# A graph network layer on one core: a list of 220 units, edge lines by one gather, and two row operations moved to VectorE

**Profiler page.** How to read it: one execution, slowest core, us unless ns; L and a number is a source line. 1 busy time by engine, 2 the same in 40 slices (tenths; PEclk the granted TensorE clock), 3 DMA queues, 4 the chain that set the end, 5 groups by cost and what they waited for, 6 DMA issues and landing times.

```text
span 2148.1 us, 36489 instructions
## 1 busy us (share of the span) xinstructions
PE 1794.9 (84%) x11523; PEld 1381.8 (64%) x11523; DVE 1543.1 (72%) x4743; ACT 1065.4 (50%) x2345; POOL 1290.5 (60%) x1340
## 2 busy tenths in 40 slices
PE   7728888889888888887788888888887759999997
PEld 6515555556665666565566666666655749998997
DVE  7854444447787878777788778888864858877886
ACT  2425444545554555555455545545532556555553
POOL 7325455657777777777777777777771022433341
PEclk9759999999999999999999999999997569999999
DMA  6243333323333333333333333333337432232220
GB/s 200 67 133 93 89 89 89 101 87 99 106 106 108 104 106 104 108 105 100 109 101 107 105 103 107 107 108 106 101 109 255 138 106 64 84 97 69 78 80 8
DMA packets 132442, 222.03 MB, mean 103 GB/s; under 512 B 33747, under 2 KB 93742, under 8 KB 132132
## 3 DMA queue, kind: packets, MB, share of 16 engines
q0 software_dynamic: 56352, 148.09, 24.3%
q1 hardware_dynamic: 61412, 61.18, 8.9%
q10 hardware_dynamic: 14496, 10.53, 1.5%
HBM read 188.71 MB, written 33.77 MB: 104 GB/s over the span
## 4 chain that ended last, share of the span: by engine, by line
PE 38%; POOL 32%; issue 12%; DVE 7%; ACT 2%; DMA 2%; DVEq 0%; ACTq 0%; POOLq 0%; SPq 0%
POOL ring L1312 28%; PE p_m L1419 5%; PE p_q L1498 4%; PE p_y L1693 4%; PE p_s L1693 4%; PE p_b L1679 3%; PE p_b L1409 3%; PE p_nd L1572 2%; PE p_nd L1574 2%; PE p_q L1604 2%; PE p_m L1679 2%; PE p_nd L1679 2%; POOL x1r L1320 2%; PE p_y L1503 2%; POOL x1r L1326 1%
## 5 line engine op out<-in xcount | busy, mean ns | idle before, releaser
L1312 POOL DMA_INDIRECT ring<-node_table,unit_src x976 | 957.8, 981 | 397.0 <-issue 285.1
L1835 ACT CAST adj<-p_b 128x392 f16<-128x392 f32 x608 | 294.4, 484 | 575.1 <-PE p_b L1409 573.9
L2057 DVE TENSOR_TENSOR one_src<-iota,codes 128x512 bf16<-128x512 bf16 x608 | 274.6, 452 | 354.2 <-PE p_b L1409 350.5
L1419 PE MATMUL p_m<-node_halves,adj 128*128 128x512 f16 x1862 | 504.8, 389 | 3.0 <-DVE rows_v L2084 2.2
L1572 PE MATMUL p_nd<-ring,unit_sel 128*128 128x256 f16 x976 | 236.3, 281 | 100.5 <-DMA ring<-node_table,unit_src 48.6
L1409 PE MATMUL p_b<-one_edge,one_src 128*128 128x98 bf16 x2432 | 316.1, 267 | 2.7 <-ACT adj L1835 1.2
L1409 PEld LDWEIGHTS p_b<-one_edge,one_src 128*128 128x128 bf16 x2432 | 239.3, 116 | 78.2 <-issue 11.3
L1419 PEld LDWEIGHTS p_m<-node_halves,adj 128*128 128x128 f16 x1862 | 186.3, 104 | 131.5 <-issue 25.7
L1574 PE MATMUL p_nd<-ring,unit_sel 128*128 128x256 f16 x976 | 236.9, 281 | 0.0
L2057 DVE TENSOR_TENSOR one_edge<-iota,codes 128x392 bf16<-128x392 bf16 x608 | 234.2, 385 | 0.0
L1572 PEld LDWEIGHTS p_nd<-ring,unit_sel 128*128 128x128 f16 x976 | 112.2, 115 | 160.9 <-issue 103.7
(11 more groups left out here) (385 smaller groups left out, 3924.9 us busy)
## 6 DMA issues: line engine op xcount, KB each, us to landing
ring<-node_table,unit_src POOLq DMA_INDIRECT x976
xin<-in_x SPq DMA_DIRECT2D x98, 128.0 KB, 2.8
w1raw<-in_w SPq DMA_DIRECT2D x8, 1024.0 KB, 5.3
w2raw<-in_w SPq DMA_DIRECT2D x8, 1024.0 KB, 6.7
res<-in_x SPq DMA_DIRECT2D x7, 896.0 KB, 10.5
mixed_rows<-rows_out_m SPq DMA_DIRECT2D x49, 128.0 KB, 2.4
res<-mixed_rows SPq DMA_DIRECT2D x7, 896.0 KB, 11.0
node_features<-res ACTq DMA_DIRECT2D x20, 256.0 KB, 2.6
```

What stands on the lines that cost most here:

```text
L1312: nc.gpsimd.indirect_dma_start(ring[:, i % RING, c, :], None, table, bass.IndirectOffsetOnAxis(unit_src[:, i, c:c + 1], 0)).then_inc(lande ...
L1419: mm = pe.matmul(p_m[:], adj[:, k % 2, h, :], node16[:, h, :], start=(h == 0), stop=(h == NBLK - 1))
L1835: nc.scalar.copy(adj[:, n // SPV % 2, :, n % SPV * 2 * IB:(n % SPV + 1) * 2 * IB] .rearrange("p h (u r) -> p h u r", r=2), p_b[n % 2][:, 0 ...
L2057: V.tensor_tensor(tile[:, n % ONER], iota4[:, 0:m, :], codes[:, q % 2, a, at:at + IB].rearrange("p (m u) -> p m u", m=1) .broadcast_to([P, ...
```

**Timings so far.**

| what | before |
|---|---|
| median of 3 runs | 2144.84 us (2141.27 to 2151.53) |
| the profiled execution: its own time, and its span | 2149.81 us, 2148.1 us |
| busy share TensorE, VectorE, ScalarE, GpSimd | 84%, 72%, 50%, 60% |
| chain that ended last, by engine | TensorE 38%, GpSimd 32%, issue 12%, VectorE 7% |
| its largest line | gathers of units (L1312) 28%; the two row operations (L1320, L1326) 2% and 1% |
| the 8 matmuls of a unit (L1572, L1574) | 281 ns each, 976 of each line |
| a VectorE operation on 128x256 f32 (L2185) | 422 ns |
| a unit's one-hot and its sum on VectorE (L2121, L2133) | 435 and 415 ns |
| first gather of edge lines for units (L1351) | at 131.1 us |

**Reference program.**

```python
xn = layernorm(x)
# graph convolution, with self-loops and symmetric normalisation
h = xn @ W
msgs = h[src] * (dinv[src] * dinv[dst])[:, None]
gnn = relu(segment_sum(msgs, dst, N) + b)
# mixing: linear attention of 8 heads, two normalisations, a small MLP
q, k = elu(q) + 1, elu(k) + 1
t = q @ (k.T v) / (q @ sum(k))
x1 = layernorm(t + xn) * ln1_g + ln1_b
y = gelu(x1 @ W1.T + b1) @ W2.T + b2
mix = layernorm(y + x1) * ln2_g + ln2_b
x = x + gnn + mix
# routing to 8 experts, each node to one, 1024 hidden columns
x = x + moe(layernorm(x))
```

**Change tried.** The chip now subtracts from a unit's place in the list the number of block changes that cannot occur before the half in use begins (24, or nothing, by which half it is), so that the list has 220 places and not 244. The src and dst rows of edges are copied, DRAM to DRAM, into one tensor where they lie side by side, and one gather fetches both, for the groups of the dense half and for the lines of the units. The weight and the bias of the first normalised rows (`row_scaled`, `row_biased`) move from GpSimd to VectorE.

```diff
-NGI = NWIN + NBLK - 1
+UFROM = 24
+NGI = NWIN + NBLK - 1 - UFROM
...
+    edge_rows_d = nc.dram_tensor("edge_rows", (NT * P + 1, 2, P), I32, kind="Internal").ap()
...
+            for i, rows_l in enumerate((srcR, dstR)):
+                sp.dma_start(edge_rows_d[0:NT * P, i, :], rows_l[0:NT * P]).then_inc(g["dma_both"], 16)
+                sp.dma_start(edge_rows_d[NT * P:NT * P + 1, i, :], rows_l[NT * P:NT * P + 1]).then_inc(g["dma_both"], 16)
...
+                link(V.tensor_scalar(unit_shift[:], first_ok[:], float(UFROM), None, ALU.mult))
+                link(V.tensor_scalar(head_key[:], head_key[:], unit_shift[0:nw, 0:1], None, ALU.subtract))
...
-                link(V.tensor_tensor(unit_blk[:], node_n[:, 0:2], unit_f[:], ALU.subtract))
+                link(V.scalar_tensor_tensor(unit_blk[:], node_n[:, 0:2], unit_shift[:, 0:1], unit_f[:], ALU.add,
+                                            ALU.subtract))
...
-                nc.gpsimd.indirect_dma_start(src_e[:], None, srcR,
-                                             bass.IndirectOffsetOnAxis(item_chunk[:, q:q + 1], 0)
-                                             ).then_inc(edge_rows, 16)
-                nc.gpsimd.indirect_dma_start(dst_e[:], None, dstR,
+                nc.gpsimd.indirect_dma_start(edge_e[:].rearrange("p a e -> p (a e)"), None,
+                                             edge_rows_d.rearrange("r a e -> r (a e)"),
                                              bass.IndirectOffsetOnAxis(item_chunk[:, q:q + 1], 0)
                                              ).then_inc(edge_rows, 16)
...
-            def row_scaled(c):
-
-                pool.wait_ge(x1n_ok, c + 1)
-                wait(pool, y_sum, c - 1)
-                nc.gpsimd.tensor_tensor(x1r[:, c % 2, :], x1n[:], g["bias_b"]["ln1g"][:], ALU.mult
-                                        ).then_inc(x1_scaled, 1)
-
-            def row_biased(c):
-
-                pool.wait_ge(x1_scaled, c + 1)
-                nc.gpsimd.tensor_tensor(x1r[:, c % 2, :], x1r[:, c % 2, :], g["bias_b"]["b2"][:], ALU.add
-                                        ).then_inc(x1_row, 1)
...
+            pool.wait_ge(dma_both, 16 * 4)
             edges_of(0)
             for h in range(2):
-                for line, rows_l in ((line_src, srcR), (line_dst, dstR)):
-                    nc.gpsimd.indirect_dma_start(line[:, h, :], None,
-                                                 rows_l[0:NT * P].rearrange("(u c) e -> u (c e)", c=GU),
-                                                 bass.IndirectOffsetOnAxis(unit_row[:, h:h + 1], 0)
-                                                 ).then_inc(line_in, 16)
+                nc.gpsimd.indirect_dma_start(line_e[:, h].rearrange("p c a e -> p (c a e)"), None,
+                                             edge_rows_d[0:NT * P].rearrange("(u c) a e -> u (c a e)", c=GU),
+                                             bass.IndirectOffsetOnAxis(unit_row[:, h:h + 1], 0)
+                                             ).then_inc(line_in, 16)
...
+            def row_scaled(c):
+
+                v.wait_ge(x1n_ok, c + 1)
+                wait(v, y_sum, c - 1)
+                nc.vector.tensor_tensor(x1r[:, c % 2, :], x1n[:], g["bias_b"]["ln1g"][:], ALU.mult
+                                        ).then_inc(x1_scaled, 1)
+
+            def row_biased(c):
+
+                v.wait_ge(x1_scaled, c + 1)
+                nc.vector.tensor_tensor(x1r[:, c % 2, :], x1r[:, c % 2, :], g["bias_b"]["b2"][:], ALU.add
+                                        ).then_inc(x1_row, 1)
...
+                if k == 11 and 0 <= b - 1 < NBLK:
+                    row_scaled(b - 1)
+                if k == 0 and 0 <= b - 2 < NBLK:
+                    row_biased(b - 2)
```

More of the change, by code:

```diff
@@ L54 @@
 assert NGRP <= NBLK and SKIP <= NGD and NGI <= 2 * P and 2 * (NWIN // 2) == NWIN and NWIN // 2 <= P
+assert min((c // GU - WIN2) + (NGD * P - c) // (P // 2) for c in range((NCHUNK + 1) // 2, NCHUNK + 1)) >= UFROM
+assert max(c // GU + (SKIP * P - 1 - c) // (P // 2) for c in range((NCHUNK - 1) // 2 + 1)) < NGI
+assert (NCHUNK + 1) // 2 >= GU * WIN2 and (NCHUNK - 1) // 2 < GU * NWIN
 assert SKIP * P <= NITEM - NGD * P + P - 1 and NGRP * P >= NITEM and (2 * SKIP + 1) == NGRP
@@ L187, in build @@
         dma_table = sem("dma_table")
+        dma_both = sem("dma_both")
         prepare(nc, sb, ps, sem, locals())
@@ L201, in prepare @@
 def prepare(nc, sb, ps, sem, g):
-    (x, dstR, dstF, table, acc, res, halves, item_chunk, item_dst, place_in, item_block, ncol, rstd, nmr, dinv, headmask,
+    (x, srcR, dstR, dstF, table, edge_rows_d, acc, res, halves, item_chunk, item_dst, place_in, item_block, ncol, rstd, nmr, dinv, headmask,
      ident, col, eps_ln, wq_sb, w1t_sb, w2t_sb, dma_w, consts, v1, sqd) = (g[k] for k in (
-        "x", "dstR", "dstF", "table", "acc", "res", "halves", "item_chunk", "item_dst", "place_in", "item_block", "ncol",
+        "x", "srcR", "dstR", "dstF", "table", "edge_rows_d", "acc", "res", "halves", "item_chunk", "item_dst", "place_in", "item_block", "ncol",
         "rstd", "nmr", "dinv", "headmask", "ident", "col", "eps_ln", "wq_sb", "w1t_sb", "w2t_sb", "dma_w",
@@ L253, in prepare @@
         first_ok = sb("first_ok", [P, 1], st=st)
+        unit_shift = sb("unit_shift", [P, 1], st=st)
         hist = sb("hist", [P, NGRP], st=st)
@@ L909, in edges_to_output @@
 def edges_to_output(nc, sb, ps, sem, g):
-    (srcR, dstR, x, table, mixed, dma_table, unit_block, unit_row, unit_base, unit_sign, unit_from, acc, res, node16, item_chunk, item_dst, place_in, item_block, ncol, sqd, rstd, nmr, kvz, ident, col,
+    (edge_rows_d, x, table, mixed, dma_table, dma_both, unit_block, unit_row, unit_base, unit_sign, unit_from, acc, res, node16, item_chunk, item_dst, place_in, item_block, ncol, sqd, rstd, nmr, kvz, ident, col,
      wq_sb, w1t_sb, w2t_sb, dma_w, v1, headmask) = (g[k] for k in (
-        "srcR", "dstR", "x", "table", "mixed", "dma_table", "unit_block", "unit_row", "unit_base", "unit_sign",
+        "edge_rows_d", "x", "table", "mixed", "dma_table", "dma_both", "unit_block", "unit_row", "unit_base", "unit_sign",
         "unit_from", "acc", "res", "halves", "item_chunk", "item_dst", "place_in", "item_block", "ncol", "sqd", "rstd",
@@ L964, in edges_to_output @@
         kr = yn
-        src_e, dst_e = early.take("src_e", [P, P], I32), early.take("dst_e", [P, P], I32)
+        edge_e = early.take("edge_e", [P, 2, P], I32)
+        src_e, dst_e = edge_e[:, 0, :], edge_e[:, 1, :]
         high_e = early.take("high_e", [P, P], I32)
@@ L968, in edges_to_output @@
         lines = Space(nc, g["res_at"], g["nodes_end"])
-        line_src, line_dst = (lines.take(n, [P, 2, GU * P], I32) for n in ("line_src", "line_dst"))
+        line_e = lines.take("line_e", [P, 2, GU, 2, P], I32)
         line_f, line_code = (lines.take(n, [P, 2, GU * P]) for n in ("line_f", "line_code"))
@@ L1336, in step @@
                         rows_of_unit(i + RING)
[L1337 to L1343, removed]
             pool.wait_ge(ln1b_in, 16)
@@ L2061, in code @@
             def code(q):
-                v.wait_ge(edge_rows, 32 * (q + 1))
+                v.wait_ge(edge_rows, 16 * (q + 1))
                 wait(v, turned_codes, q)
@@ L2137, in line_codes @@
             def line_codes(h):
-                V.tensor_copy(line_f[:, h, :], line_src[:, h, :]).then_inc(line_ok, 1)
+                by_chunk = line_f[:, h, :].rearrange("p (c e) -> p c e", c=GU)
+                dst_by_chunk = line_code[:, h, :].rearrange("p (c e) -> p c e", c=GU)
+                line_src, line_dst = line_e[:, h, :, 0, :], line_e[:, h, :, 1, :]
+                V.tensor_copy(by_chunk, line_src).then_inc(line_ok, 1)
                 v.wait_ge(line_ok, 2 * h + 1)
-                chain(V.tensor_scalar(line_src[:, h, :], line_dst[:, h, :], 1, None, ALU.arith_shift_right))
+                chain(V.tensor_scalar(line_src, line_dst, 1, None, ALU.arith_shift_right))
                 chained()
                 for c in range(GU):
-                    chain(V.tensor_scalar(line_code[:, h, c * P:(c + 1) * P], line_src[:, h, c * P:(c + 1) * P],
+                    chain(V.tensor_scalar(line_code[:, h, c * P:(c + 1) * P], line_e[:, h, c, 0, :],
                                           unit_sign[:, 0:1], unit_from[:, h, c:c + 1], ALU.mult, ALU.add))
@@ L2148, in line_codes @@
                 chained()
-                V.scalar_tensor_tensor(line_code[:, h, :], line_dst[:, h, :], unit_base[:, h:h + 1],
-                                       line_code[:, h, :], ALU.subtract, ALU.add).then_inc(line_ok, 1)
+                V.scalar_tensor_tensor(dst_by_chunk, line_dst, unit_base[:, h:h + 1],
+                                       dst_by_chunk, ALU.subtract, ALU.add).then_inc(line_ok, 1)
             def line_turned(r):
@@ L2612, in _ @@
                 one_hots(s)
-            v.wait_ge(line_in, 16 * 4)
+            v.wait_ge(line_in, 16 * 2)
```

**Effect.** Faster: a run takes 4.2% less time than it did.

The kernel after takes 2056.51 us (median of four runs, 2048.32 to 2059.38) against 2145.52 us before (median of four runs, one more than above), a ratio of 0.9577 with a 95% interval of 0.9541 to 0.9613: 89 us less. The profiled execution took 2055.57 us, its span is 2053.9 us.

What follows compares the result with a forecast made beforehand. The prediction took GpSimd to bound the kernel between 500 and 1500 us. TensorE's gain of 109 us at most, minus 15 for VectorE, plus 2 for line gathers, gave 96: 2145 - 96 = 2049 us, 2005 to 2095 8 times in 10.

Steps and rivals of the forecast that it cites:

- That GpSimd bounds the stretch: Between 500 and 1500 us GpSimd bounds the kernel, preparing node-table gathers one after the other at 1.26 us each.
- the 228 us off it: GpSimd work removed: 121 us of unit gathers, 83 of row operations, 24 of edge gathers; about 200 in its full stretch.
- TensorE's waits that would go: At TensorE's matmul on gathered rows: 39.8 us of waiting goes, with most of 18.9 us charged to issue, counted 40 + 15.
- 24 units' matmuls at 54 us: TensorE loses the unit matmuls of 24 list places, 24 x 8 x 0.281 = 54 us.
- The rows on VectorE as a cost of 15 us: VectorE takes 41 us of rows, loses 20 us of unit work, and makes TensorE wait an estimated 15 us more.
- The rival that the rows would make VectorE the bound, at 2170 us: In 500 to 1500 us, rows delay VectorE's one-hots, stalling TensorE 2.5 us a block, 122 us more; chance of slower 0.03.
- the forecast 90%: VectorE's busy share after taking the rows and losing unit work, forecast at about 90%.
- The early parts: Early edge-row copy costs little, since gathers of it start only after 130 us; merged line gathers save about 2 us.

**Why the prediction was right in the total, with two terms too large and one of the wrong sign.**

**The main cause.** Before, GpSimd issued the gathers of the units one after the other, with no wait but 0.3 us between two, and set the pace of the stretch from about 500 to 1500 us, where these gathers alone are 51% of the chain that ended last; the change takes enough off it that TensorE sets the pace. In the kernel before, a quarter of the gathers taken away alone (their rows left out of the sums) gave 47 us (2101.4 instead of 2148.3 us), and 168 matmuls, 14 us of TensorE's busy time, taken from TensorE alone gave nothing (2144.0 us, ratio 0.999, 0.997 to 1.001). After the change, GpSimd waits 123.5 us of 1000 for unit matmuls, where it waited 2.4 us.

**The result.** Forecast were 2049 us, between 2005 and 2095; measured were 2056.5 us.

**That GpSimd bounds the stretch, and that not all of the 228 us off it would count:** held. GpSimd went below TensorE, and 89 us came out.

**TensorE's waits that would go, 40 us for gathered rows and 15 us charged to issue at the same matmul:** the first went to nothing (no such wait in 300 to 1440 us after). The second did not go: 18.9 us before (300 to 1540 us), 34.6 us after (300 to 1440 us). GpSimd's relief alone measured 47 us, against the 55 of the two terms.

**24 units' matmuls at 54 us:** too large. The step that failed took the mean duration of a matmul, 281 ns, as its cost. In the timeline the eight matmuls of a unit start 0.11 us apart, so a unit takes TensorE 0.87 us, and its busy time differs by 20 us between lists of 244 and of 220. With the list alone back at 244 the kernel took 2083.9 us, so the shorter list is worth 27 to 31 us once TensorE sets the pace; beyond the 20 us of work, TensorE is idle 8 us longer with the long list (308 against 299 us). The Trainium skill, page "Perfetto Trace Analysis", section "Per-instruction lifecycle", says that a matmul's end in a profile is a model and not measured; starts 0.11 us apart under durations of 0.27 us fit that, though they do not show how the end is got.

**The rows on VectorE as a cost of 15 us:** wrong in sign. The forecast let VectorE hold TensorE up for them. They take 98 x 0.42 = 41 us of VectorE, as priced, but on GpSimd they had slowed the one-hots that ran beside them: 452 and 385 ns before, 419 and 356 ns after, which is 38 us over the 608 of each form, and with its other operations VectorE came out 46 us less busy. With the rows alone put back on GpSimd the kernel took 2075.0 us, so that their move is worth 18 to 21 us though GpSimd had room for them. With 98 products of their size added to GpSimd in the kernel after, whose results nobody reads, it took 2080.0 us, some 23 us more, and two one-hots beside them took 0.83 and 0.88 us instead of 0.39 and 0.35. So the meeting of the two engines costs by itself what the move back costs. Whether rows that come late add to it with the rows on GpSimd, where VectorE is spared their 41 us, is not separated. The Trainium skill, page "SBUF — State Buffer", section "Who interferes with whom", says that a VectorE operation with two SBUF inputs contends with a GpSimd one that reads SBUF, which the trace bears out. It also calls the ports that the two share an exclusive lock. The trace agrees: the two one-hots ended 0.29 and 0.22 us after the ends of the two products beside them, and all 26 of 128x392 that began beside an added product ended 0.22 to 0.23 us after a product's end.

**The rival that the rows would make VectorE the bound, at 2170 us,** did not come, for the same reason: in 500 to 1500 us VectorE is busy 819.2 us, or 82% and not the forecast 90%, against 801.2 before, and TensorE does more work in the same stretch (876.8 us, 840.1 before).

**The early parts:** the copy of edge rows and the merged gathers of lines together moved the first ring gather by 1.3 us in the two profiles, as small as forecast. That is within the scatter: in the four other runs with the same early part it starts at 147.3 to 150.0 us, against 151.6 after and 152.9 before.

The three measured parts, 47 for GpSimd's relief, 27 to 31 for the shorter list and 18 to 21 for the rows' meeting with VectorE, sum to 92 to 99 us beside 89. They were measured from different kernels and overlap somewhat. The merged edge gathers were not tried alone; what they save of GpSimd is part of its relief.

**A part that was not forecast.** TensorE's busy time fell by 40 us, 20 of them with the shorter list. In the kernel after with 98 gathers added to GpSimd, TensorE waits for rows again, and the same matmuls are busy 1773.8 us instead of 1754.7; its mean granted clock is then 0.925 instead of 0.935 (0.928 before). Whether the clock makes the difference was not tested.

That the total came so near is luck, since the errors cancel: 54 for the matmuls was some 25 us too much, the waits some 8 too much, and the rows some 35 too little.

**What to carry to other kernels.**

When one engine issues without a pause and the next is close behind it, price its relief by the waits that the next engine has for it (40 to 55 us here, 47 measured), not by the time taken off it (228 us). Price pipelined matmuls by the distance of their starts in a timeline, not by their mean duration. Before moving elementwise work from GpSimd to a busy VectorE, look in the timeline at what VectorE's operations last beside GpSimd's: the move can leave VectorE less busy.

**What the runs showed of the hardware that was not expected.**

VectorE one-hots with two inputs in SBUF took 0.83 and 0.88 us beside GpSimd products of 128x256 f32, and 0.39 and 0.35 us without; they ended 0.29 and 0.22 us after the end of the product beside them. Sums with one input in PSUM kept their 0.41 us beside such products, and 98 more gathers issued by GpSimd left the one-hots at 419 and 356 ns. GpSimd loses time as well: the rows on it in the kernel before took 0.96 us in the median where a one-hot of VectorE ran as they began (44 of 98), and 0.75 us where none ran beside them (27 of 98). Gathers cost GpSimd 0.94 to 0.95 us each in the median, whether they fetch 1 KB of the table or 512 B of an edge row for each partition (medians 946 ns and 944 ns); between two gathers of the table lie 0.30 us.
